# A transformer tower in fp32 on one core: first loads, relative-key transfers and side work of batch 0 in another order

## What was changed

The token load is cut in two: batch 0's tokens come first, the other seven batches' behind the first weights and the key table. The loads of the token-0 constants move from the SyncE queue to ScalarE's, and their sums and splits to the head of VectorE's program. One embedding instead of five precedes the transposes of batch 0; the seven others follow q and the first tiles a. The rows of the relative keys go by four transfers instead of eight. The value table is split in batch 0's steps 4 and 5 instead of ahead of batch 0. `AHEAD = 0` puts batch 1's first q tile behind batch 0's first scores instead of ahead of them. GpSimd does one third of batch 0's `place_rel` ahead of its heads and the others behind heads 1 and 3; in the other batches the first third stands behind head 9 instead of head 7. The order in which some SBUF tensors are allocated changes too (left out).

```diff
--- before.py
+++ after.py
@@ -86,9 +86,10 @@
 FIRST_FRONT = [[("x", 0)], [("q", 0), ("q", 1)], [("q", 2)], [("a", 0), ("a", 1)], [("a", 2), ("a", 3)],
                [("b", 0), ("b", 1)], [("b", 2), ("k", 0)], [("k", 1), ("k", 2)], [("v", 0), ("v", 1)], [("v", 2), ("v", 3)]]
 LAST_TAIL = [[(kind, j) for kind in kinds for j in range(TILES[kind])] for kinds in (("c0",), ("r1", "c1"), ("o",))]
-FRONT_DMAS = 12
-AHEAD = 1
-SIXTEEN = 16
+FRONT_DMAS = 8
+SPLIT_BEHIND = {1: 2, 2: 3, 4: 4, 5: 5}
+VALUES_HIGH, VALUES_LOW = 4, 5
+AHEAD = 0
 G_BANKS = 4
 ON_ACT = {"x", "q", "k", "a", "b", "v"}
 ON_DVE = {"x", "q", "k", "v", "r0", "c0", "r1", "c1", "o"}
@@ -123,7 +124,7 @@
 
 TURN, WEIGH = 2, 3
 NORMALISE = 3
-COPY_Q, PLACE_REL = (1, 5, 9), (7, 11, 11)
+COPY_Q, PLACE_REL = (1, 5, 9), (9, 11, 11)
 
 
 def of_row(t, g):
...
@@ -288,6 +291,7 @@
 
         def load(name):
             return sem("ld_" + name)
+        ld_others = load("others")
         ld_tok, ld_emb, ld_rel, ld_t0, ld_hot, ld_hot_v, ld_bias, ld_proj, ld_b1 = map(
             load, ("tok", "emb", "rel", "t0", "hot", "hot_v", "bias", "proj", "b1"))
         iota_done = sem("iota_done")
@@ -371,8 +375,8 @@
             return batch_tiles[b.k]
 
         EMB_BANKS = 8 - G_BANKS
-        first_embeddings, first_added = range(5), range(2)
-        embeddings_behind, added_behind = {0: (5,), 2: (6, 7)}, {0: (2, 3), 2: (4,), 3: (5, 6, 7)}
+        first_embeddings, first_added = range(1), range(1)
+        embeddings_behind, added_behind = {2: (1, 2, 3), 3: (4, 5), 4: (6, 7)}, {2: (1,), 3: (2, 3, 4), 4: (5, 6, 7)}
         def x_bank(b):
 
             return bank[7] if b.i is None and b.k == 0 else bank[3]
@@ -399,11 +403,10 @@
         def place_rows(eng, b):
 
             eng.wait_ge(moved["a"], b.at(TILES["a"], TILES["a"]))
-            for lo, hi in ((0, SIXTEEN), (SIXTEEN, ROWS)):
-                for quadrant in range(4):
-                    e, r = quadrant // 2, REL * quadrant
-                    eng.dma_start(rel_whole[r + lo:r + hi, :, :],
-                                  a_stage[ROWS * e + lo:ROWS * e + hi, :, :]).then_inc(front_dma, 16)
+            for quadrant in range(4):
+                e, r = quadrant // 2, REL * quadrant
+                eng.dma_start(rel_whole[r:r + ROWS, :, :],
+                              a_stage[ROWS * e:ROWS * e + ROWS, :, :]).then_inc(front_dma, 16)
 
         def place_columns(eng, b):
 
@@ -415,7 +418,8 @@
 
         @block.sync
         def _(sp):
-            sp.dma_start(tok_sb, tok.rearrange("b s -> (b s)").partition_broadcast(VOCAB)).then_inc(ld_tok, 16)
+            tokens = tok.rearrange("b s -> (b s)")
+            sp.dma_start(tok_sb[:, 0:S], tokens[0:S].partition_broadcast(VOCAB)).then_inc(ld_tok, 16)
             sp.dma_start(etab_sb, etab).then_inc(ld_emb, 16)
             sp.dma_start(pe_sb, pe.rearrange("(t p) d -> p t d", p=128)).then_inc(ld_emb, 16)
             def load_chunks(first, behind_last):
@@ -426,10 +430,8 @@
 
             load_chunks(0, 2)
             sp.dma_start(key_raw, key_ab).then_inc(ld_rel, 16)
+            sp.dma_start(tok_sb[:, S:NTOK], tokens[S:NTOK].partition_broadcast(VOCAB)).then_inc(ld_others, 16)
             load_chunks(2, len(chunks))
-            for e in range(2):
-                sp.dma_start(key_t0_sb[64 * e:64 * e + 64, :], key_t0).then_inc(ld_t0, 16)
-            sp.dma_start(val_t0_sb[:], val_t0_in.rearrange("(o a) d -> o a d", o=1)).then_inc(ld_t0, 16)
             for n in range(4):
                 sp.dma_start(key_hot_raw[REL * n:REL * n + REL, :], key_hot).then_inc(ld_hot, 16)
             sp.dma_start(hot_sb, val_hot.rearrange("(t p) f -> p t f", p=128)).then_inc(ld_hot_v, 16)
@@ -528,18 +530,14 @@
             pool.wait_ge(raw_lo, 4)
             copy_q(Batch(0), 0)
             low_weights(4, len(chunks))
-            place_hot()
             pool.wait_ge(raw_lo, len(chunks))
             pool.wait_ge(key_split, 2)
             for j in range(1, TILES["q"]):
                 copy_q(Batch(0), j)
+            pool.wait_ge(low_set, 5)
+            place_rel(Batch(0), 0)
+            place_hot()
             pool.wait_ge(hot_placed, 2 * TC)
-            pool.wait_ge(low_set, 5)
-            for j in range(THIRDS):
-                place_rel(Batch(0), j)
-            pool.wait_ge(rel_ready, THIRDS)
-            pool.wait_ge(ld_bias, 16)
-            add_bias(Batch(0))
 
             def scale(b, h):
 
@@ -550,14 +548,19 @@
             def batch(b):
                 for h in range(H):
                     scale(b, h)
+                    if h == 1 and b.k == 0:
+                        place_rel(b, 1)
+                        pool.wait_ge(ld_bias, 16)
+                        add_bias(b)
+                    if h == 3 and b.k == 0:
+                        place_rel(b, 2)
                     if h == 1 and b.exists(1):
                         add_bias(b.after(1))
+                    for j in range(THIRDS):
+                        if PLACE_REL[j] == h and b.exists(1):
+                            place_rel(b.after(1), j)
                     if h in COPY_Q and b.exists(1):
                         copy_q(b.after(1), COPY_Q.index(h))
-                    if h in PLACE_REL and b.exists(1):
-                        for j in range(THIRDS):
-                            if PLACE_REL[j] == h:
-                                place_rel(b.after(1), j)
 
             def split_w1(n):
 
@@ -685,6 +688,9 @@
         @block.scalar
         def _(act):
             act.dma_start(ident[:], ident_in).then_inc(ld_emb, 16)
+            for e in range(2):
+                act.dma_start(key_t0_sb[64 * e:64 * e + 64, :], key_t0).then_inc(ld_t0, 16)
+            act.dma_start(val_t0_sb[:], val_t0_in.rearrange("(o a) d -> o a d", o=1)).then_inc(ld_t0, 16)
 
             def split(n):
 
@@ -701,8 +707,6 @@
             split(0)
             std(0)
             split(1)
-            act.wait_ge(ld_rel, 16)
-            act.activation(key_hi[:], key_raw[:], ACT.Copy).then_inc(key_split, 1)
 
             def exps(b, h):
 
@@ -748,22 +752,23 @@
                         exps(b, s + 1)
                     if s >= b.ahead:
                         side(tl)
+                    if b.k == 0 and s == VALUES_HIGH:
+                        act.wait_ge(ld_val, 48)
+                        act.activation(val_sb[:], val_raw, ACT.Copy).then_inc(val_split, 1)
 
             for step, tl in enumerate(first_front):
                 side(tl)
-                if step in (0, 2):
-                    for n in (2, 3) if step == 0 else (4, 5):
-                        split(n)
+                if step == 0:
+                    act.wait_ge(ld_rel, 16)
+                    act.activation(key_hi[:], key_raw[:], ACT.Copy).then_inc(key_split, 1)
+                if step in SPLIT_BEHIND:
+                    split(SPLIT_BEHIND[step])
                 if step == 5:
                     act.wait_ge(ld_hot, 16 * 4)
                     act.activation(key_hot_sb[:], key_hot_raw[:], ACT.Copy).then_inc(key_hot_ready, 1)
                 if step == 7:
                     std(1)
                     act.activation(unused[:], eps_sb[:], ACT.Exp)
-                if step == 10:
-                    act.wait_ge(ld_val, 48)
-                    act.activation(val_sb[:], val_raw, ACT.Copy).then_inc(val_split, 1)
-            act.wait_ge(hot_placed, 2 * TC)
             batch(Batch(0))
             for k in range(1, B - 1):
                 batch(Batch(k))
@@ -816,10 +821,25 @@
             dve.wait_ge(iota_done, 1)
             dve.tensor_copy(iota_f[:], iota_i[:]).then_inc(iota_cast, 1)
             dve.wait_ge(iota_cast, 1)
-            dve.wait_ge(ld_tok, 16)
-            for c in range(B):
+            def one_hot(c):
                 dve.tensor_scalar(onehot[:, c * S:c * S + S], tok_sb[:, c * S:c * S + S], float(VOCAB - 1),
                                   iota_f[0:VOCAB, 0:1], ALU.min, ALU.is_equal).then_inc(onehot_ready, 1)
+
+            dve.wait_ge(ld_tok, 16)
+            one_hot(0)
+            dve.wait_ge(ld_t0, 16 * 3)
+            dve.tensor_tensor(key_t0s[:], key_t0_sb[:, 0:1], key_t0_sb[:, 1:2], ALU.add).then_inc(t0_ready, 1)
+            dve.tensor_tensor(val_t0s[:], val_t0_sb[:, 0, :], val_t0_sb[:, 1, :], ALU.add).then_inc(t0_ready, 1)
+            dve.wait_ge(t0_ready, 2)
+            dve.wait_ge(t0_cleared, 2)
+            dve.wait_ge(low_set, 1)
+            of_heads = val_t0[:].rearrange("p (h d) -> p h d", d=DH)
+            every = val_t0s[:].unsqueeze(1).to_broadcast([1, HALF, DH])
+            dve.tensor_copy(of_heads[0:1], every).then_inc(t0_high, 1)
+            dve.tensor_copy(at_0[0:1, 0:1], ones[0:1, 0:1]).then_inc(t0_high, 1)
+            dve.tensor_copy(at_0[REL:REL + 1, 0:1], ones[REL:REL + 1, 0:1]).then_inc(t0_high, 1)
+            dve.wait_ge(t0_high, 3)
+            high_low(dve, of_heads[REL:REL + 1], every, of_heads[0:1]).then_inc(t0_ready, 1)
 
             def moments(b):
 
```

(42 more changed lines are left out.)

## What the kernel has to compute

```python
h = token_embedding(x) * sqrt(192) + pe                     # x: 8 batches x 256 tokens
# attention of 12 heads of 64, on layernorm(h)
qkv = (x @ qkv_w.T).reshape(b, n, 3, 12, 64).transpose(2, 0, 3, 1, 4)
attn = einsum('bhqd,bhkd->bhqk', q, k) * scale
r_p_k = tab_kv[iv] + tab_kh[ih]                             # relative keys: row and column distance
attn = attn + einsum('bhqd,qkd->bhqk', q, r_p_k) * scale
attn = softmax(attn)
out = einsum('bhqk,bhkd->bhqd', attn, v)
r_p_v = tab_vv[iv] + tab_vh[ih]                             # relative values
out = out + einsum('bhqk,qkd->bhqd', attn, r_p_v)
h = h + out.reshape(b, n, 768) @ proj_w.T + proj_b
h = h + gelu(layernorm(h) @ in_weight.T + in_bias) @ out_weight
```

## The kernel as it stood

| | before |
|---|---|
| time, median of 3 runs (lowest to highest) | 514.97 us (513.78 to 516.3) |
| the profiled execution: its time / its span | 515.01 / 513.2 us |
| busy in the span: TensorE / its weight loads | 477.5 (93%) / 448.2 us (87%) |
| busy: VectorE / ScalarE / GpSimd | 371.2 / 341.5 / 238.5 us |
| TensorE busy in 0 to 10, 10 to 20, 20 to 30, 30 to 40 us | 1.71, 9.46, 9.70, 8.57 us |
| TensorE busy in 40 to 50, 50 to 60, 60 to 70, 70 to 80 us | 7.84, 9.11, 9.32, 8.32 us |
| batch 0: rows normalised / transposes begin / q begins | 13.0 / 14.85 / 17.73 us |
| size of two of the first transfers: tokens / positions | 560 / 192 KB |
| one `place_rel` of two pairs of heads on GpSimd | 1.04 + 1.28 us |
| longest wait of GpSimd for the relative transfers | 5.3 us |

### One profiled run, no edit

The page is one execution under the profiler, slowest core; times in us unless marked ns, Lnnn a source line. Parts: engine busy times, 40 slices in busy tenths (PEclk is TensorE's granted clock), DMA queues, the critical chain, the costliest instruction groups (busy, mean ns, idle before and its releaser), DMA issues.

```text
span 513.2 us, 11968 instructions
## 1 busy us (share of the span) xinstructions
PE 477.5 (93%) x4448; PEld 448.2 (87%) x4448; DVE 371.2 (72%) x956; ACT 341.5 (67%) x926; POOL 238.5 (46%) x224
## 2 busy tenths in 40 slices
PE   3997989999999999999999999999998898799996
PEld 3896878998999899989998999899997787799996
DVE  4597658878887888797879787977888898532220
ACT  2575886877587767866787677768767767253431
POOL 1889537643753565455545644573465452000000
PEclk9998998999999999999999999999999899799999
DMA  8841240012002200210021002100303000000000
GB/s 209 172 63 33 77 63 3 2 26 38 1 3 33 31 2 2 35 29 2 2 35 29 1 3 42 23 1 2 55 10 107 1 3 1 0 17 17 32 31 32
DMA packets 9891, 16.27 MB, mean 32 GB/s; under 512 B 3181, under 2 KB 7476, under 8 KB 9620
## 3 DMA queue, kind: packets, MB, share of 16 engines
q1 hardware_dynamic: 9690, 15.45, 15.0%
q10 hardware_dynamic: 144, 0.07, 0.1%
HBM read 7.64 MB, written 2.36 MB: 19 GB/s over the span
## 4 chain that ended last, share of the span: by engine, by line
PE 62%; ACT 10%; DVE 7%; POOL 6%; DMA 5%; issue 4%; SPq 4%; POOLq 0%; DVEq 0%
PE bank L1033 17%; PE bank L1062 7%; PE bank L1052 6%; PE bank L1218 6%; PE bank L1159 6%; PE bank L1088 5%; DMA rel_whole<-rel_stage 4%; PE bank L1082 4%; ACT P L712 4%; PE bank L1075 3%; SPq L413 3%; POOL rel L186 3%; DVE OT L677 3%; PE bank L1077 3%; PE bank L1076 2%
## 5 line engine op out<-in xcount | busy, mean ns | idle before, releaser
L547 POOL TENSOR_TENSOR P<-P,rden 128x512 f32<-128x512 f32 x96 | 98.4, 1040 | 131.5 <-DVE rden L877 131.5
L712 ACT ACTIVATE P<-bank,negmax 128x256 f32<-128x256 f32 x192 | 89.1, 470 | 10.3 <-DVE negmax L872 8.7
L721 ACT ACTIVATE PT_hi<-bank 128x512 fp32r<-128x512 f32 x96 | 57.4, 598 | 57.8 <-PE bank L1062 57.6
L677 DVE TENSOR_TENSOR OT<-bank,OT 64x225 f32<-64x225 f32 (+2 forms) x224 | 84.7, 378 | 5.4 <-PE bank L1082 0.6
L1062 PE MATMUL bank<-ident,P 128*128 128x128 f32 x384 | 61.7, 283 | 13.2 <-DVE PT_lo L186 9.6
L186 DVE TENSOR_TENSOR PT_lo<-bank,PT_hi 128x512 fp32r<-128x512 f32 x96 | 65.4, 681 | 9.4 <-ACT PT_hi L721 9.1
L872 DVE TENSOR_REDUCE negmax<-bank 128x2 f32<-128x512 f32 x96 | 61.6, 683 | 7.3 <-PE bank L1052 7.1
L1075 PE MATMUL bank<-PT_hi,V_hi 128*128 128x256 f32 x192 | 61.6, 321 | 3.0 <-ACT OT L730 1.4
L1062 PEld LDWEIGHTS bank<-ident,P 128*128 128x128 f32 x384 | 41.6, 141 | 24.4 <-issue 10.9
L1033 PE MATMUL bank<-x_hi,wa_hi 128*128 128x256 f32 x192 | 56.2, 302 | 3.3 <-DVE x_lo L186 3.3
L1082 PE MATMUL bank<-WT,val_sb 96*64 96x90 f32 (+1 forms) x528 | 54.8, 257 | 0.4
(11 more groups left out here) (111 smaller groups left out, 1309.5 us busy)
## 6 DMA issues: line engine op xcount, KB each, us to landing
rel_whole<-rel_stage SPq DMA_DIRECT2D x32, 96.0 KB, 3.4
rel_whole<-rel_stage SPq DMA_DIRECT2D x32, 90.0 KB, 2.9
out<-OT SPq DMA_DIRECT2D x8, 192.0 KB, 2.0
raw_sb<-in_qkw SPq DMA_DIRECT2D x3, 384.0 KB, 10.9
raw_sb<-in_qkw SPq DMA_DIRECT2D x6, 192.0 KB, 10.6
val_raw<-in_val_rel SPq DMA_DIRECT2D x3, 264.0 KB, 10.3
pw_sb<-in_proj_w SPq DMA_DIRECT2D x1, 576.0 KB, 4.2
rel_whole<-in_w SPq DMA_DIRECT2D x1, 576.0 KB, 4.9
```

Of the source, the lines that this page charges most:

```text
L547: pool.tensor_tensor(P[h % 3][:], P[h % 3][:], rden[:, h % 4, :].unsqueeze(2).to_broadcast([128, TC, S]), ALU.mult).then_inc(probs_scaled, 1)
L677: ins = eng.tensor_tensor(dst, src, dst, ALU.add)
L712: ins = act.activation(P[h % 3][:, t, :], score_bank[h % 2][:, t * S:t * S + S], ACT.Exp, bias=negmax[:, h % 4, t:t + 1], accum_out=den[:, ...
```

## Forecast, written ahead of the run

TensorE was taken to set the time, busy for 477.5 of 513.2 us. Start 0, first scores -3.5 and +1.5, steady batches -2 sum to -4.0 us, so 511.0 us, range 507.0 to 514.5 us.

## On the chip

Slower: a run takes 1.3% more time than it did.

| | before | after |
|---|---|---|
| time, median (lowest to highest) | 514.94 us (513.78 to 516.3) | 521.81 us (520.82 to 523.38) |
| ratio after / before, 95% interval | | 1.0127 [1.0091, 1.0164] |
| span of the profiled execution | 513.2 us | 519.8 us |
| batch 0: relative terms begin on GpSimd / first scores | 39.2 / 42.4 us | 45.5 / 48.1 us |
| batch 0: fourth / fifth pair of scores | 63.7 / 71.0 us | 70.2 / 80.7 us |

The kernel is slower by 6.9 us (6.6 us in the spans of the two profiled executions, from which the milestones come). Batch 1 begins 9.7 us later; the six batches 1 to 6 give back 2.0 us, and what follows the start of batch 7 another 1.1 us, whose cause was not tried. The milestones are read from the timelines of TensorE and GpSimd; a batch's time is the difference of the last row but one, divided by six.

What follows compares the result with a forecast made beforehand.

Steps and rivals of the forecast that it cites:

- four issues fewer make that about 37.3 us: Batch 0: with four row transfers fewer issued ahead of the columns', relative terms start at about 37.3 instead of 39.19 us.
- The start: Ahead of q: first matmul 1.9 us sooner, q some 3.7 us sooner, embeddings returning behind it cost 3.65 us; counted even.
- The first scores: Batch 0: TensorE's gaps of 1.91 and 1.08 us and half-speed scores go, 3.5 us gained; moved work gives back 1.5 us.
- The steady batches: Later batches: GpSimd, held 5.3 us by the transfer behind head 7, finds the data there behind head 9; 2 us gained.
- The way to a slower kernel that was named: TensorE at half speed through q and embeddings, batch 0's transposes stalled, no gains: about 517.5 us; slower by over 0.5%: 0.08.

## Looking back

### Why the prediction was wrong

The prediction was 511.0 us, in a range of 507.0 to 514.5; the kernel took 521.81 us.

**The main cause.** The change sends the 17 rows of relative keys of each of four groups in one transfer instead of in two, of 16 and of 1. A transfer over 17 partitions ran on one DMA engine: while the four of them were alone under way, the busy share of the sixteen engines was 0.06 and the rate 23 GB/s, and the data of batch 0 was there 19.9 us behind the first issue (45.5 against 25.6 us), where it took 11.0 us before (39.2 against 28.2). TensorE stood idle for 10.6 us before batch 0's first scores. With nothing but the 16 and 1 put back, the changed kernel took 511.9 us, 9.9 us less than with 17 in one, and 0.6% faster than the kernel before; cut as 9 and 8 instead it took 512.2 us. The kernel before with nothing but the one transfer of 17 took 578.9 us.

The Trainium skill, "DMA: Bandwidth & Descriptors", section "Why a DMA increments its semaphore by 16 and not by 1", says that a transfer is spread over the largest number of engines, up to 16, that divides the slowest dimension (not counting those of size 1) of both its source and its destination; worked out from it, 17 partitions get one engine, 16 sixteen, 9 nine. The traces agree: packets of one row each ran one at a time with 17 rows (share 0.06), up to sixteen at once with 16 and 1 (share 0.72), and up to nine at once with 9 and 8 (share 0.39). No other number above 16 was tried for these rows.

**The step that failed** is the one that said "four issues fewer make that about 37.3 us". The relative terms of batch 0 were to start on GpSimd at 37.3 instead of 39.2 us because four transfers fewer are issued ahead of the columns'. They started at 45.5 us. The step put the time of the merged transfers themselves at no more than before, without a reason: the trace before showed 96 KB over 16 partitions landing in 3.4 us and 6 KB over one in 2.5 us, and nothing of 102 KB over 17. The saving in issue was small too: the columns' transfers left at 30.7 us behind four row transfers, and at 30.8 and 31.6 us behind eight (rows as 9 and 8, and as 16 and 1).

**The start** (the first embedding 1.9 us and q 3.7 us sooner, and the embeddings moved behind q taking that back): the first embedding came 3.5 us sooner and q 4.1 us sooner, at 13.67 instead of 17.73 us. The moved embeddings did not take all of it back: the rows' transfers were issued 2.6 us sooner. With the rows sent as 16 and 1 again the relative terms began at 37.45 us, near the 37.3 that were forecast, though with twelve issues, not eight: the earlier start, not the fewer issues, bought it.

**The first scores** (3.5 us gained, 1.5 us given back by the work moved among batch 0's heads): with the rows as 16 and 1 the first scores came 2.3 us sooner than before (40.1 against 42.4 us), but batch 1 began 1.9 us later (89.4 against 87.5 us), so 4.2 us were given back within batch 0, not 1.5; with the rows as 9 and 8 they came 3.3 us sooner and all of it was given back (batch 1 from 87.5 us). The gain was sized about rightly, the loss not. Of the 4.2 us, 3.12 us are one idle stretch of TensorE, behind the value table's split of 2.85 us on VectorE. With the rows as 16 and 1 and the split ahead of batch 0 again, 2.2 us were given back, but the medians with the split ahead and among the heads were 510.8 and 511.9 us, with overlapping intervals; how much of it reaches the end is open. What the two thirds of GpSimd's relative terms among the heads cost was not tried by itself.

**The steady batches** (2 us gained, as the first third of the next batch's relative terms stands behind head 9 instead of head 7): the size was right. This one edit took the kernel before from 514.4 to 512.0 us, and the changed kernel's batches 1 to 6 were 0.34 us shorter each. The reason given, that the data is there behind head 9, held where the rows went in two transfers (GpSimd waited 2.6 us for them, all of it in batch 0) and not in the changed kernel, where GpSimd waited about 3.8 us in each later batch and TensorE waited for GpSimd only 0.9 us in all.

**The gain that is left.** It is about the 2.4 us of that one edit: the whole change with the rows as 16 and 1, or as 9 and 8, took 511.9 and 512.2 us, and that edit alone 512.0. The other 2 us of the forecast gain, 3.5 at the first scores less 1.5 given back, did not come.

**What hid the size of the fault.** The slow transfers are issued in all eight batches. With GpSimd's relative terms behind head 7 they cost 8.5 us in each of batches 1 to 6; behind head 9 GpSimd waits less (just under 1 us a batch on average in the kernel before with both edits, 3.8 us in the changed kernel), TensorE hardly waits for it, and a batch took 49.2 us with the transfer of 17 and 49.3 us without it. With both edits made to the kernel before it took 519.2 us. Only batch 0, which has no head to hide behind, pays. So one part of the change covered most of what another broke: 6.9 us were lost, where the transfer of 17 alone costs 64.

**The way to a slower kernel that was named** (TensorE kept at half speed through q and the embeddings, 3 us, stalls from the moved work, 3 us, and no gain at the first scores, 3.5 us: given as 517.5 us) is not what happened. TensorE was at half pace no longer than before: q's matmuls followed each other every 0.21 us until 17.4 us and every 0.12 us from there, 3.7 us at the slow pace against 4.0 us in the kernel before (the trace has no record of the clock before 17.5 us). The granted clock did fall, to 0.50 in 43 to 45 us, but behind the idle stretch that the transfers made. Added to the forecast of 511.0 us, those three terms make 520.5 us and not 517.5; that this lies near the measured time is luck.

### What to carry to other kernels

When a change merges transfers, do not only count issues: ask over how many partitions the merged one runs, and look at the busy share of the DMA engines while it is alone under way; 0.06 of sixteen engines is one. Here the four issues more (rows in eight transfers, not four) kept the queue busy for 5.0 to 5.9 us instead of 3.5, and saved 10 us of the kernel's time. Test the parts of a change one by one: one part here hid nine tenths of another's cost, and one part alone gained as much as all of them did with the transfers put right. Long transfers that the steady state hides still show in the first round, where nothing runs ahead of them.

### What the runs showed of the hardware that was not expected

A transfer of 102 KB within SBUF over 17 partitions moved at 23 to 28 GB/s, through one engine: its rows of 6 KB followed each other, 0.25 to 0.27 us each. The same rows as 9 and 8 moved at 78 GB/s, with a share of 0.39 and up to nine rows at once, and as 16 and 1 at 111 GB/s, with a share of 0.72 and up to sixteen at once. A transfer of 96 KB over 16 partitions landed in 3.4 us.

TensorE's granted clock fell in the long idle stretch: 1.00 while it worked from 20 to 37 us, 0.73 in 40 to 43 us and 0.50 (the level of 1.2 GHz) in 43 to 45 us, and batch 0's first scores, sixteen matmuls, then took 2.1 us. The kernel before fell to 0.50 in the same stretch (43 to 45 us) with no gap longer than 1.91 us ahead of it, and its first scores took 2.1 us as well, so here the long stretch cost its length and hardly more through the clock. In the steady batches it did cost more: with the transfer of 17 alone in the kernel before, idle stretches of about 7 us were followed by a clock of 0.50 in 146 to 152 us, and over the run the same matmuls took 14.3 us more. Where the clock falls also differs between traces: with only the change to head 9, which leaves the program up to 44 us as it is, it stayed at 1.00 in 42 to 44 us and was 0.50 in 50 to 52 us.
